# The last stage of a two-layer graph network handled two blocks at a time, with its two products on VectorE and their sum on TensorE

## The chip, the cores and the metric

One NeuronCore of a Trainium2 chip (trn2) runs the whole program. The metric is the device time of one launch in microseconds (us). The engines are named as in the profile: PE is TensorE (PEld its weight loads), DVE is VectorE, ACT is ScalarE, POOL is GpSimd, SP is SyncE, which here only starts transfers.

## What is computed

50,000 nodes with 128 features and 50,000 edges sorted by destination go through an attention layer (L0), a normalisation, a graph attention layer with 4 heads of 32 columns (L1), and a last normalisation. The change lies in the end of L1:

```
xl = (h @ W_l + b_l).reshape(n, H, C)
xr = (h @ W_r + b_r).reshape(n, H, C)
feat = leaky_relu(xl[src] + xr[dst], 0.2)
e = einsum('ehc,hc->eh', feat, att)
m = segment_max(e, dst);  p = exp(e - m[dst]);  alpha = p / segment_sum(p, dst)[dst]
out = segment_sum(alpha[:, :, None] * xl[src], dst).reshape(n, H * C) + bias
msg_n = out / max(norm(out), 1e-12)
gat_out = msg_n * norm(h) * scale
return layernorm(x + (x + gat_out))
```

Each node also has an edge to itself, whose message is its own row of `xl`.

## The kernel before

The nodes (and edges) are cut into 98 blocks of 512: 128 partitions with 4 rows ("lanes") each. Four stages run one after the other, each over the 98 blocks, as a software pipeline written out per engine. An engine's program is a loop over steps s, and in step s it works on block s minus a lag; `since(...)` waits on semaphores (counters) keep buffers safe. The stages are A (edge attention of L0), B (the dense part for the nodes, which also writes the left rows `xl_d`, the right rows `xr_d` and `x1_d` to HBM), C (edge scores and running sums of L1, which writes one row of 136 numbers for each edge position into `gat_d`: 128 sums, 4 maxima, 4 denominators) and D, the final node stage, in which the change lies.

In stage D, for one block g:

- POOL (L641) issues four indirect transfers, one for each lane, that gather the last `gat_d` row of 128 nodes each into `d.g`, a ring of 4 block buffers. The fourth block back must have released its buffer (`d.part_e`).
- DVE takes the larger of the edges' and the node's own maximum (`d_top`, L1179) and the two differences (L1196, L1197), and ACT takes their exponential (L1426).
- DVE forms the denominator and the two shares (L1168, L1170, L1185, L1187).
- POOL multiplies the gathered sums by their shares (L652, into `d.o`), DVE multiplies the node's own row by its share (L1207, into `d.o2`), DVE adds the two (L1230), POOL adds the bias row `rows[:, 6]` (L657).
- ACT squares and sums each lane (L1409) and takes the root (L1415). DVE makes the factor (L1217, L1224, L1234) and `y = o2 * factor + x1` for each lane (L1246), then the statistics (L667, L676).
- ACT takes the root of the variance (L694), DVE its inverse and the offset (L683, L687), ACT normalises the four lanes (L699), and SP stores the block. Exponential and root need different tables on ACT, so there are two table loads for each block.

SP loads the own rows (`d.xl`) one step after the gathers and `d.x1` two steps after. TensorE has no work in stage D. The programs of DVE and ACT are loops with eight blocks in one turn (`steps`), that of POOL is written out in full (`all_steps`). `d_step` of the four engines and the tiles of `d` are what the diff touches, with two more preparing instructions at the start of the program. A `Fori` turn of DVE is a branch back to L1168. In POOL's program the order for a step is: four gathers of block s, then L652 and L657 of block s-2.

Of the kernel before, what the change touches and what calls it, by code (L numbers as in the profile page):

```python
# [30 lines left out]
N_MEMSETS, N_PREP, SOFT, N_FIX = 20, 23, 10, 27  # L31
# [4 lines left out]
REACH = 2  # L36
GATHERED = 4
# [7 lines left out]
def back(blk, lag):  # L45
    return blk[0], blk[1] - lag, blk[2]
# [69 lines left out]
def build(nc, t, out):  # L116
    ctx = ExitStack()
    with ctx:
# [248 lines left out]
        d.y = tile2()  # L367
        d.res = tile2()
        d.top = sb("d_top", [P, LANES * H1])
        d.ex = [sb(f"d_ex{k}", [P, 2, LANES * H1]) for k in range(2)]  # L370
        d.diff = sb("d_diff", [P, 2, LANES * H1])
        d.dn = sb("d_dn", [P, LANES * H1])
        d.ss = sb("d_ss", [P, LANES])
        d.nrm = sb("d_nrm", [P, LANES])
        d.fac = sb("d_fac", [P, LANES])
        d.ln = stats_tiles("d_ln")
        d.go = sem("d_go")
        d.top_ready = sem("d_top_ready")
        d.diffs = sem("d_diffs")
        d.exps = sem("d_exps")  # L380
        d.shares = sem("d_shares")
        d.part_e = sem("d_part_e")
        d.part_s = sem("d_part_s")
        d.sum_es = sem("d_sum_es")
        d.o_ready = sem("d_o_ready")
        d.sq_ready = sem("d_sq_ready")
        d.nrm_ready = sem("d_nrm_ready")
        d.fac_ready = sem("d_fac_ready")
        d.y_ready = sem("d_y_ready")
        d.g_in = sem2("d_g_in")  # L390
# [19 lines left out]
        def wide(ap):  # L410
            return ap.unsqueeze(2).to_broadcast([P, LANES * H1, C1])

        def gsum(ap):
            return ap.rearrange("p (j f) -> p j f", j=LANES)[:, :, 0:P].rearrange("p j (h e) -> p j h e", e=C1)
# [25 lines left out]
        def _(eng):  # L440
# [69 lines left out]
            def d_step(s):  # L510
                g = back(s, 1)
                if active(g):
                    k = parity(g)
                    if since(g, 2):
                        eng.wait_ge(d.part_s, total(back(g, 2), 1))
                    eng.dma_start(d.xl[k], xl_d[bass.ds(at(g, W), W), :].rearrange("(p j) f -> p (j f)", p=P)).then_inc(d.xl_in[k], 16)
                g = back(s, 2)
                if active(g):
                    k = parity(g)
                    if since(g, 2):  # L520
# [1111 lines left out]
```

## Time and profile before

| | us |
|---|---|
| median of 3 runs | 4041.8 (4038.01 to 4044.09) |
| the profiled execution, its own time | 4040.63 |
| its span in the profile | 4038.8 |
| first gather of stage D, from the span's start | 3163.03 |
| stage D, from that gather to the end of the span | 875.8 |

The span is the time from the first to the last recorded instruction; the execution's own time is 1.8 us longer. A group row of the profile gives the line, engine, operation, tiles written and read, shapes and count, then the busy time in us and the mean ns of one, then the idle time of the engine just before these instructions with what ended it. A timeline row gives start, duration, engine, line, operation and count, and in brackets the idle time before it.

### The profile page before, as it was taken

Reading aid. Unit: us, or ns where it says so; the run is one execution under the profiler, and the core shown is the slowest. Engines: PE = TensorE matmul, PEld = TensorE weight load, DVE = VectorE, ACT = ScalarE, POOL = GpSimd, SP = SyncE. Lnnn points to the kernel's source line nnn. Section 1 sums busy time; section 2 is a strip of 40 time slices with the busy share of each in tenths; the row PEclk is TensorE's granted clock in tenths of the full one; section 3 lists DMA queues with packets and bytes.
Section 4 is the critical chain, followed back from the end, with each engine's and each line's share of the span. In section 5 each row is a group of like instructions: output and inputs, shape, how many; then the busy total and the mean of one; then the engine's idle time right before and its main releaser. Section 6 shows DMA issues by size and latency. Waiting matters only on the chain. (4 is left out here: it accounts for less than half of the span.)

```text
span 4038.8 us, 64773 instructions
## 1 busy us (share of the span) xinstructions
PE 1809.0 (45%) x9058; PEld 1362.1 (34%) x9058; DVE 3209.9 (79%) x13546; ACT 2272.3 (56%) x6967; POOL 2915.6 (72%) x2850
## 2 busy tenths in 40 slices
PE   5888888888698999989970000000000000000000
PEld 4766777777466666666650000000000000000000
DVE  5777777777698999989967888888888677777777
ACT  1333322333399999999963333333333476666676
POOL 5777777777477777777737777777777577777775
PEclk9999999999799999999975555555555555555555
DMA  3444444444344444444433444444444344444443
GB/s 93 135 137 137 137 137 136 136 134 135 109 150 157 149 157 157 157 152 154 155 114 112 129 127 126 130 131 122 130 131 126 96 127 118 123 120 125 119 121 109
DMA packets 267310, 530.44 MB, mean 131 GB/s; under 512 B 60381, under 2 KB 62881, under 8 KB 266929
## 3 DMA queue, kind: packets, MB, share of 16 engines
q1 hardware_dynamic: 191521, 370.97, 26.7%
q0 software_dynamic: 75408, 156.24, 15.4%
q14 instruction: 367, 3.01, 0.3%
q8 instruction: 14, 0.23, 0.0%
HBM read 318.76 MB, written 208.20 MB: 130 GB/s over the span
## 5 line engine op out<-in xcount | busy, mean ns | idle before, releaser
L611 POOL DMA_INDIRECT arena<-xl_d,srcs x392 | 390.8, 997 | 147.2 <-issue 119.3
L699 ACT ACTIVATE arena<-arena,b_ln_nbias,b_ln_rstd 128x128 f32<-128x128 f32 x1176 | 473.1, 492 | 18.0 <-DVE b_ln_nbias L687 18.0
L611 POOL DMA_INDIRECT arena<-xr_d,dsts x392 | 392.6, 1002 | 119.4 <-issue 79.5
L547 POOL DMA_INDIRECT arena<-in_x,srcs x392 | 375.5, 958 | 142.5 <-issue 141.9
L641 POOL DMA_INDIRECT arena<-gat_d,a_lasti x392 | 397.2, 1013 | 110.2 <-issue 94.1
L552 POOL DMA_INDIRECT arena<-in_x,dsts x392 | 384.6, 981 | 119.5 <-issue 97.2
L1565 PE MATMUL bank<-c_fixm,onesq 128*128 128x128 f32 x8 | 2.0, 438 | 1040.0 <-DVE c_fixt L1121 1040.0
L580 POOL DMA_INDIRECT arena<-agg_d,a_lasti x392 | 373.9, 954 | 118.6 <-issue 101.6
L1447 PE MATMUL bank<-ident,arena 128*128 128x128 f32 x1568 | 266.2, 296 | 208.6 <-DMA arena<-in_x,srcs 143.2
L1565 PEld LDWEIGHTS bank<-c_fixm,onesq 128*128 128x128 f32 x8 | 1.8, 327 | 1040.1 <-issue 1040.1
L760 DVE CUSTOM_DVE_ANT_0 arena<-bank,arena 128x129 f32<-128x129 f32 x784 | 196.8, 288 | 192.9 <-PE bank L1467 165.0
L1385 ACT ACTIVATE arena<-arena,c_soft 128x32 f32<-128x32 f32 x1568 | 342.8, 307 | 3.2
L1281 ACT ACTIVATE arena<-bank,a_take 128x128 f32<-128x128 f32 x784 | 212.8, 383 | 233.5 <-DVE a_part L800 180.7
L1377 ACT ACTIVATE c_soft<-c_gap 128x32 f32<-128x32 f32 x98 | 22.6, 230 | 462.8 <-DVE c_gap L1064 462.8
L1447 PEld LDWEIGHTS bank<-ident,arena 128*128 128x128 f32 x1568 | 184.4, 152 | 284.7 <-issue 183.7
L667 DVE BATCH_NORM_STATS2 b_ln_stats<-arena 128x6 f32<-128x128 f32 x1176 | 247.7, 273 | 12.9 <-ACT arena L699 10.2
L1466 PE MATMUL bank<-keyx,arena 128*128 128x258 f32 x784 | 251.9, 404 | 6.0 <-DVE a_soft L760 6.0
L1467 PE MATMUL bank<-keye,arena 66*128 66x258 f32 x784 | 251.0, 403 | 0.0
L1470 PE MATMUL bank<-valx,arena 128*128 128x256 f32 x784 | 248.6, 399 | 0.0
L1471 PE MATMUL bank<-vale,arena 66*128 66x256 f32 x784 | 246.2, 396 | 0.0
L591 POOL TENSOR_TENSOR arena<-arena,rows 128x512 f32<-128x512 f32 x98 | 124.6, 1271 | 156.3 <-ACT arena L699 156.0
L826 DVE SCALAR_TENSOR_TENSOR arena<-arena,a_keep 128x128 f32<-128x128 f32 x784 | 224.4, 347 | 3.0 <-DVE arena L826 1.6
(204 smaller groups left out, 6841.3 us busy)
## 6 DMA issues: line engine op xcount, KB each, us to landing
state_d<-arena SPq DMA_DIRECT2D x98, 520.0 KB
arena<-xl_d SPq DMA_DIRECT2D x196, 256.0 KB, 2.8
gat_d<-arena SPq DMA_DIRECT2D x98, 272.0 KB, 2.6
agg_d<-arena SPq DMA_DIRECT2D x98, 256.0 KB
arena<-in_xT SPq DMA_DIRECT2D x98, 256.0 KB
arena<-in_x SPq DMA_DIRECT2D x98, 256.0 KB
x_d<-arena SPq DMA_DIRECT2D x98, 256.0 KB
xl_d<-arena SPq DMA_DIRECT2D x98, 256.0 KB
```

What stands on the lines that cost most here:

```text
L547: eng.indirect_dma_start(a.xs[ring(s, GATHERED)][:, j * P:(j + 1) * P], None, t["x"][:, :], bass.IndirectOffsetOnAxis(ap=srcs[:, at_col + ...
L552: eng.indirect_dma_start(a.xd[ring(s, GATHERED)][:, j * QCOL:j * QCOL + P], None, t["x"][:, :], bass.IndirectOffsetOnAxis(ap=dsts[:, at_co ...
L580: eng.indirect_dma_start(b.agg[k][:, j * P:(j + 1) * P], None, agg_d[:, :], bass.IndirectOffsetOnAxis(ap=a.lasti[:, at_col + j:at_col + j ...
L611: eng.indirect_dma_start(buf[ring(s, GATHERED)][:, j * P:(j + 1) * P], None, tab[:, :], bass.IndirectOffsetOnAxis(ap=col[:, at_col + j:at_ ...
L641: eng.indirect_dma_start(d.g[ring(s, GATHERED)][:, j * GROW:(j + 1) * GROW], None, gat_d[:, :], bass.IndirectOffsetOnAxis(ap=a.lasti[:, at ...
L667: eng.bn_stats(ln.stats[:, j, :], src[:, j * P:(j + 1) * P]).then_inc(ln.moments, 1)
L699: eng.activation(dst[:, j * P:(j + 1) * P], src[:, j * P:(j + 1) * P], ACT.Identity, bias=ln.nbias[:, j:j + 1], scale=ln.rstd[:, j:j + 1]) ...
L1385: eng.activation(c.pv[k][:, q], c.xl[ring(g, GATHERED)][:, q], ACT.Copy, scale=so[:, i:i + 1]).then_inc(c.weighted, 1)
L1447: mm = eng.transpose(dst[:, j * P:(j + 1) * P], src[:, j * P:(j + 1) * P], ident[:, :])
L1466: eng.matmul(bank[1 + j % 2][:, 0:H0 * QCOL], a.xsT[k][:, q], keyx[:, :], start=True, stop=False)
L1467: eng.matmul(bank[1 + j % 2][:, 0:H0 * QCOL], a.ext[k][:, q], keye[:, :], start=False, stop=True).then_inc(a.keys, 1)
L1470: eng.matmul(value_bank(g, j), a.xsT[k][:, q], valx[:, :], start=True, stop=False)
```

## The change

Blocks are handled in 49 pairs (eight lanes of 128 nodes in one step). Both products are done by DVE, in place, on 128x1024 tiles (new L1181). TensorE adds them: for each half of the pair one matmul with the identity as weights and the scaled gathered rows as data, and a second one that accumulates the scaled own rows, into one PSUM bank each. Eight banks hold four pairs. ACT squares and DVE's `y` read the sum from PSUM. The last bias is added once to the left bias row and subtracted from the right bias row, so that `xl + xr` stays as it was and the shares, which sum to 1, carry it into the output. POOL only gathers, into a ring of three pair buffers: before the gathers of pair s it waits until TensorE has added pair s-3. All engines' stage D is written out in full. On SP one transfer covers a pair.

```diff
-        d.x1, d.xl = tile2(), tile2()
-        d.g = [tile(P, LANES * GROW) for _ in range(GATHERED)]
-        d.o, d.o2 = tile(), tile2()
+        d.x1, d.xl = tile2(P, 2 * W), tile2(P, 2 * W)
+        d.g = [tile(P, WIDE * GROW) for _ in range(3)]
+        d.y, d.res = tile2(P, 2 * W), tile2(P, 2 * W)
...
+        def d_bank(p, half):
+            return bank[2 * (p % 4) + half]
...
 # SP
+            for s in range(PAIRS + D_LAGS):
+                if s < PAIRS:
+                    if s >= 2:
+                        eng.wait_ge(d.added, s - 1)
+                    eng.dma_start(pair(d.xl[s % 2]), pair_rows(xl_d, s)).then_inc(d.xl_in[s % 2], 16)
+                g = s - 2
+                if 0 <= g < PAIRS:
+                    if g >= 2:
+                        eng.wait_ge(d.y_ready, WIDE * (g - 1))
+                    eng.dma_start(pair(d.x1[g % 2]), pair_rows(x1_d, g)).then_inc(d.x1_in[g % 2], 16)
+                g = s - 5
+                if 0 <= g < PAIRS:
+                    eng.wait_ge(d.applied, WIDE * (g + 1))
+                    eng.dma_start(pair_rows(out, g), pair(d.res[g % 2])).then_inc(d.out_done[g % 2], 16)
...
 # POOL
+            for s in range(PAIRS):
+                if s >= 2:
+                    eng.wait_ge(d.g_in[s % 2], WIDE * times(s - 2))
+                if s >= 3:
+                    eng.wait_ge(d.added, s - 2)
+                eng.sem_inc(d.go, 1)
+                for j in range(WIDE):
+                    n = WIDE * s + j
+                    eng.indirect_dma_start(
+                        d.g[s % 3][:, j * GROW:(j + 1) * GROW], None, gat_d[:, :],
+                        bass.IndirectOffsetOnAxis(ap=a.lasti[:, n:n + 1].bitcast(U32), axis=0),
+                    ).then_inc(d.g_in[s % 2], 16)
...
 # DVE, preparation
+            eng.tensor_tensor(rows[:, 3, :], rows[:, 3, :], rows[:, 6, :], ALU.add).then_inc(prep_dve, 1)
+            eng.tensor_tensor(rows[:, 4, :], rows[:, 4, :], rows[:, 6, :], ALU.subtract).then_inc(prep_dve, 1)
...
 # DVE, end of parts(g)
+                for i, rows_j in enumerate((result(g)[:, :, 0:P], d.xl[g % 2].rearrange("p (j f) -> p j f", j=WIDE))):
+                    part = rows_j.rearrange("p j (h e) -> p j h e", e=C1)
+                    share = jh(ex[:, i, :]).unsqueeze(3).to_broadcast([P, WIDE, H1, C1])
+                    eng.tensor_tensor(part, part, share, ALU.mult).then_inc(d.parts, 1)
...
+            for s in range(PAIRS + D_LAGS):
+                for lag, stage in ((5, scales), (1, tops), (4, sums), (4, moments), (2, parts)):
+                    if 0 <= s - lag < PAIRS:
+                        stage(s - lag)
...
 # ACT
+            for s in range(PAIRS + D_LAGS):
+                for lag, stage in ((1, d_exps), (5, d_apply), (3, d_norms), (4, d_root)):
+                    if 0 <= s - lag < PAIRS:
+                        stage(s - lag)
...
 # PE
+            for g in range(PAIRS):
+                eng.wait_ge(d.parts, 2 * (g + 1))
+                if g >= 4:
+                    eng.wait_ge(d.y_ready, WIDE * (g - 3))
+                for half in range(2):
+                    js = slice(half * LANES, (half + 1) * LANES)
+                    eng.matmul(d_bank(g, half)[:, :], ident[:, :], d.g[g % 3].rearrange("p (j f) -> p j f", j=WIDE)[:, js, 0:P], start=True, stop=False)
+                    mm = eng.matmul(d_bank(g, half)[:, :], ident[:, :], d.xl[g % 2].rearrange("p (j f) -> p j f", j=WIDE)[:, js, :], start=False, stop=True)
+                mm.then_inc(d.added, 1)
```

POOL's program in stage D before, two steps of it, with the semaphores that an instruction waits for:

```order
L641 DMA arena<-gat_d,a_lasti 128x136 [waits d_g_in_0,d_part_e]
L641 DMA arena<-gat_d,a_lasti 128x136 x3
L652 TENSOR_TENSOR arena<-arena,d_ex 128x512 [waits d_sum_es,d_shares]
L657 TENSOR_TENSOR arena<-arena,rows 128x512 [waits d_sum_es]
L641 DMA arena<-gat_d,a_lasti 128x136 [waits d_g_in_1,d_part_e]
L641 DMA arena<-gat_d,a_lasti 128x136 x3
L652 TENSOR_TENSOR arena<-arena,d_ex 128x512 [waits d_sum_es,d_shares]
L657 TENSOR_TENSOR arena<-arena,rows 128x512 [waits d_sum_es]
```

The same place in the changed program, three steps of it:

```order
L646 DMA arena<-gat_d,a_lasti 128x136 [waits d_g_in_1,d_added]
L646 DMA arena<-gat_d,a_lasti 128x136 x7
L646 DMA arena<-gat_d,a_lasti 128x136 [waits d_g_in_0,d_added]
L646 DMA arena<-gat_d,a_lasti 128x136 x7
L646 DMA arena<-gat_d,a_lasti 128x136 [waits d_g_in_1,d_added]
L646 DMA arena<-gat_d,a_lasti 128x136 x7
```

The two tensor operations are gone from POOL, and its first gather of each step now waits for `d_added`, the count of TensorE's sums, where it waited for its own earlier product.

DVE's program in stage D before, part of a step:

```order
L1168 TENSOR_TENSOR d_dn<-arena,d_ex 128x16 [waits d_shares,d_exps]
L1170 TENSOR_TENSOR d_dn<-d_dn,d_ex 128x16 [waits d_shares]
L1179 TENSOR_TENSOR d_top<-arena,selfs 128x16 [waits d_diffs,d_g_in_1]
L1185 RECIPROCAL d_dn<-d_dn 128x16 [waits d_shares]
L1187 TENSOR_TENSOR d_ex<-d_ex,d_dn 128x32 [waits d_shares]
L1196 TENSOR_TENSOR d_diff<-arena,d_top 128x16 [waits d_exps,d_top_ready]
L1197 TENSOR_TENSOR d_diff<-selfs,d_top 128x16
L1207 TENSOR_TENSOR arena<-arena,d_ex 128x512 [waits d_sq_ready,d_y_ready,d_xl_in_0,d_shares]
L683 RECIPROCAL d_ln_rstd<-d_ln_sd 128x4 [waits d_ln_root,d_ln_moments,d_ln_applied]
L1217 TENSOR_SCALAR d_fac<-d_nrm 128x4 [waits d_y_ready,d_nrm_ready]
L687 SCALAR_TENSOR_TENSOR d_ln_nbias<-d_ln_mv,d_ln_rstd 128x4 [waits d_ln_ready]
L1224 RECIPROCAL d_fac<-d_fac 128x4 [waits d_fac_ready]
```

And in the changed program, from the end of one step into the next (`moments` ends with L1213, `parts` is L1169 to L1181, `scales` L1219 and L1221, `tops` L1159 to L1162; after these the step goes on with `sums`, L1187 to the eight L1200, and with `moments`, the eight L1208 and eight L1213):

```order
L1213 BN_AGGR d_mv<-d_stats 128x2 [waits d_ready,d_moments]
L1213 BN_AGGR d_mv<-d_stats 128x2 x7
L1169 TENSOR_TENSOR d_dn<-arena,d_ex 128x32 [waits d_shares,d_exps]
L1171 TENSOR_TENSOR d_dn<-d_dn,d_ex 128x32 [waits d_shares]
L1173 RECIPROCAL d_dn<-d_dn 128x32 [waits d_shares]
L1175 TENSOR_TENSOR d_ex<-d_ex,d_dn 128x64 [waits d_shares]
L1181 TENSOR_TENSOR arena<-arena,d_ex 128x8x128 [waits d_xl_in_0,d_shares]
L1181 TENSOR_TENSOR arena<-arena,d_ex 128x1024
L1219 RECIPROCAL d_rstd<-d_sd 128x8 [waits d_applied,d_root]
L1221 SCALAR_TENSOR_TENSOR d_nbias<-d_mv,d_rstd 128x8 [waits d_ready]
L1159 TENSOR_TENSOR d_top<-arena,selfs 128x32 [waits d_exps,d_tops,d_g_in_0]
L1161 TENSOR_TENSOR d_diff<-arena,d_top 128x32 [waits d_tops]
```

The products, of pair s-2, are now the last thing of a step, and the wait for the gathered rows of pair s-1 (`d_g_in`, L1159) stands near the head of one.

## Rows read from the trace of the kernel before

**Rows 1.** Windows of stages C and D: stretch, us; busy PE, PEld, DVE, ACT, POOL; PEclk; DMA.
```profile
2900.00:3000.00 100.00, 0.00 (x0) 0.00 (x0) 84.67 (x204) 38.00 (x172) 76.79 (x77) 0.50 0.44 131
...
3600.00:3800.00 200.00, 0.00 (x0) 0.00 (x0) 149.59 (x598) 140.33 (x391) 146.76 (x138) 0.50 0.42 123
```
**Rows 2.** Timeline of stage D, one period of POOL and what DVE does in it.
```profile
3608.28 0.99 POOL L641 DMA_INDIRECT arena<-gat_d,a_lasti  x1
...
3610.57 0.14 DVE L1168 TENSOR_TENSOR d_dn<-arena,d_ex 128x16 f32<-128x16 f32 x1
...
3611.61 0.17 DVE L1197 TENSOR_TENSOR d_diff<-selfs,d_top 128x16 f32<-128x16 f32 x1
3611.86 0.69 DVE L1207 TENSOR_TENSOR arena<-arena,d_ex 128x512 f32<-128x512 f32 x1
3612.07 1.30 POOL L641 DMA_INDIRECT arena<-gat_d,a_lasti  x1 [0.30 <-issue]
...
3613.38 1.06 POOL L652 TENSOR_TENSOR arena<-arena,d_ex 128x512 f32<-128x512 f32 x1
3614.55 0.69 DVE L1230 TENSOR_TENSOR arena<-arena 128x512 f32<-128x512 f32 x1 [1.60 <-POOL arena L652]
...
3615.32 1.26 POOL L657 TENSOR_TENSOR arena<-arena,rows 128x512 f32<-128x512 f32 x1 [0.88 <-DVE arena L1230]
3615.41 2.17 DVE L1246 SCALAR_TENSOR_TENSOR arena<-arena,d_fac 128x128 f32<-128x128 f32 x4
...
3616.73 0.99 POOL L641 DMA_INDIRECT arena<-gat_d,a_lasti  x1
...
3617.61 0.87 DVE L667 BATCH_NORM_STATS2 d_ln_stats<-arena 128x6 f32<-128x128 f32 x4
...
3618.66 0.38 DVE L676 BATCH_NORM_AGGREGATE d_ln_mv<-d_ln_stats 128x2 f32<-128x6 f32 x4 [0.18 <-DVE d_ln_stats L667]
```
**Rows 3.** The same, cut so that the first of the four L1246 stands alone.
```profile
3623.86 1.32 DVE L1246 SCALAR_TENSOR_TENSOR arena<-arena,d_fac 128x128 f32<-128x128 f32 x1
```
**Rows 4.** Waits in the last 959 us: who waited for whom, total, times, longest.
```profile
DVE d_dn L1168 <- issue: 40.3, 10, 4.3
```
**Rows 5.** Groups by shape in the last 959 us.
```profile
L1415 ACT ACT_TABLE_LOAD x97 | 124.5, 1283 | 7.6
...
L1102 DVE TENSOR_TENSOR arena<-c_aged,arena 128x128 f32<-128x128 f32 x32 | 9.3, 292 | 1.1
```
**Rows 6.** Timeline: stage D begins; its first gather, the block's fourth gather, DVE's first instruction.
```profile
3163.03 0.97 POOL L641 DMA_INDIRECT arena<-gat_d,a_lasti  x1 [2.13 <-DMA gat_d<-c_fixo,fix_idx]
...
3166.80 0.94 POOL L641 DMA_INDIRECT arena<-gat_d,a_lasti  x1 [0.30 <-issue]
...
3169.43 0.17 DVE L1179 TENSOR_TENSOR d_top<-arena,selfs 128x16 f32<-128x16 f32 x1 [9.79 <-DMA arena<-gat_d,a_lasti]
```
**Rows 7.** Timeline of PE early in stage A; one fp32 matmul is two records.
```profile
40.13 1.12 PE L1447 MATMUL bank<-ident,arena 128*128 128x128 f32 x4 [8.77 <-DMA arena<-in_x,srcs]
...
41.04 1.07 PE L1466 MATMUL bank<-keyx,arena 128*128 128x258 f32 x2
...
41.90 1.07 PE L1467 MATMUL bank<-keye,arena 66*128 66x258 f32 x2
...
44.45 0.60 PE L1466 MATMUL bank<-keyx,arena 128*128 128x258 f32 x2
...
44.88 0.60 PE L1467 MATMUL bank<-keye,arena 66*128 66x258 f32 x2
```
**Rows 8.** Timeline of PE in stage B, at full clock: two 128x512 matmuls, then the next.
```profile
1699.84 1.98 PE L1533 MATMUL bank<-arena,w 128*128 128x512 f32 x4
1701.66 1.95 PE L1542 MATMUL bank<-wlr,arena 128*128 128x128 f32 x16
```
**Rows 9.** DMA issues in the last 959 us: KB each, median us to landing.
```profile
out<-arena SPq DMA_DIRECT2D x98, 256.0 KB, 2.8
```

More of the change, by code:

```diff
@@ L36 @@
 REACH = 2
+PAIRS, WIDE = BLOCKS // 2, 2 * LANES
 GATHERED = 4
@@ new lines, in scales @@
+            def scales(g):
+                eng.wait_ge(d.root, g + 1)
+                if g >= 2:
+                    eng.wait_ge(d.applied, WIDE * (g - 1))
+                eng.reciprocal(d.rstd[g % 2][:, :], d.sd[:, :]).then_inc(d.ready, 1)
+                eng.wait_ge(d.ready, 2 * g + 1)
+                eng.scalar_tensor_tensor(out=d.nbias[g % 2][:, :], in0=d.mv[g % 2][:, :, 0], scalar=-1.0, in1=d.rstd[g % 2][:, :],
+                                         op0=ALU.mult, op1=ALU.mult).then_inc(d.ready, 1)
@@ L1433, in _, with d_exps, d_norms @@
-            steps(eng, D_LAGS, d_step)
+            def d_exps(g):
+                eng.wait_ge(d.tops, 3 * g + 3)
+                if g >= 2:
+                    eng.wait_ge(d.parts, 2 * (g - 1))
+                eng.activation(d.ex[g % 2][:, :, :], d.diff[:, :, :], ACT.Exp).then_inc(d.exps, 1)
+            def d_norms(g):
+                eng.wait_ge(d.added, g + 1)
+                if g >= 1:
+                    eng.wait_ge(d.norms, g)
+                for j in range(WIDE):
+                    o = d_bank(g, j // LANES)[:, (j % LANES) * P:(j % LANES + 1) * P]
+                    n = WIDE * g + j
+                    if n >= LANES:
+                        eng.wait_ge(d.squares, n - LANES + 1)
+                    eng.activation(d.sq[:, (j % LANES) * P:(j % LANES + 1) * P], o, ACT.Square, accum_out=d.ss[:, j:j + 1]).then_inc(d.squares, 1)
+                eng.wait_ge(d.squares, WIDE * (g + 1))
+                if g >= 2:
+                    eng.wait_ge(d.facs, 3 * (g - 1))
+                eng.activation(d.nrm[g % 2][:, :], d.ss[:, :], ACT.Sqrt).then_inc(d.norms, 1)
@@ new lines, in d_root, with d_apply @@
+            def d_root(g):
+                eng.wait_ge(d.moments, 2 * WIDE * (g + 1))
+                if g >= 1:
+                    eng.wait_ge(d.ready, 2 * g)
+                eng.activation(d.sd[:, :], d.mv[g % 2][:, :, 1], ACT.Sqrt, bias=epsq[:, 0:1]).then_inc(d.root, 1)
+            def d_apply(g):
+                eng.wait_ge(d.ready, 2 * (g + 1))
+                if g >= 2:
+                    eng.wait_ge(d.out_done[g % 2], times(g - 2))
+                for j in range(WIDE):
+                    q = slice(j * P, (j + 1) * P)
+                    eng.activation(d.res[g % 2][:, q], d.y[g % 2][:, q], ACT.Identity,
+                                   bias=d.nbias[g % 2][:, j:j + 1], scale=d.rstd[g % 2][:, j:j + 1]).then_inc(d.applied, 1)
```

282 lines of the change are left out of this document (88 added, 194 removed).

## The prediction

> **What bounds the kernel now.** Stage D takes 875.8 of the 4038.8 us of the span, and the change touches nothing else of any weight, so I read that stage. First the windows: in the middle of stage D no engine is full. POOL is busy 146.8 of 200 us, DVE 149.6, ACT 140.3, PE not at all, and TensorE's granted clock is at its lower level, 1.2 GHz [rows 1]. A stage in which nobody is full is bound by a chain of waits, so next comes the timeline of one period [rows 2]. POOL's first gather of a block starts at 3608.28 and that of the next block at 3616.73: 8.45 us. In between stand four gathers at about 1.25 us each (0.95 us and 0.30 us of issue; three pitches from 3163.03 to 3166.80 [rows 6]), L652 for 1.06 us, a wait of 0.88 us for DVE's addition L1230, and L657 for 1.26 us. POOL is never free to run ahead: its two tensor operations and the wait between them cost 3.4 us of every block, and this sum is the period. DVE and ACT wait for POOL in it.
>
> Two things more are to be seen. When POOL and DVE meet, one of them stands: the first L1246 took 1.32 us [rows 3] beside L657, where the three behind it took (2.17 - 1.32)/3 = 0.28 us [rows 2]. And the gather at 3612.07 took 1.30 us instead of 0.94, since DVE's L1207 ran until 3612.55 [rows 2]. DVE's loop turn costs too: ten waits of about 4 us for the instruction at the head of the loop [rows 4]. 98 periods of 8.45 make 828 us; the turns, filling and emptying are the other 48.
>
> **The change, part by part.** POOL loses both tensor operations and the wait: eight gathers cost 8 x 1.25 = 10.0 us for a pair, where two blocks cost 16.9. The loop turns vanish, as the programs are written out.
>
> DVE's step for a pair, from the first instruction of `tops` to the end of `parts`: ten small operations (seven of the kind took 3610.57 to 3611.78, 0.17 us each [rows 2]; they are twice as wide now), 2.0 us; eight `y` at 0.28 us behind a first of 0.35, 2.3 us; statistics and their aggregation, 1.43 us for four lanes (3617.61 to 3619.04 [rows 2]), 2.6 us for eight; two products. A 128x1024 product is in no row. From 128x128, 0.292 us [rows 5], to 128x512, 0.69 us [rows 2], an element costs 1.04 ns, which gives 0.69 + 0.53 = 1.22 us; two of 512 would be 1.38. I take 1.2, so 2.4 us for both. Sum: 9.3 us. `scales` adds 0.4 us in front of `tops`. So DVE is busy 9.7 us for a pair. ACT is busy 140.3 x 8.45/200 = 5.9 us for a block [rows 1], of which two table loads are 2.57 [rows 5]; for a pair that is 2 x 3.4 + 2.6 = 9.3 us. All three could run at about 10 us.
>
> They can't, because of what the change adds: the ring of three buffers is released by TensorE. Follow it round. Before the gathers of pair s, POOL waits for pair s-3 to be added. The products of s-3 are the last thing in the DVE step whose head is `tops` of s-2. So, from `tops` of s-2:
>
> - DVE's step to the end of the products: 9.3 us.
> - TensorE's four matmuls of 128x512. At full clock two take 1.82 us [rows 8], so four 3.6. In the rows of stage A, a 128x258 matmul takes 0.86 us from start to start after an idle time, and 0.43 later [rows 7]; four at the lower clock are 7.0 us. PE started there at 40.13 after 8.8 us of idleness, still ran at half speed at 41.90, and at full speed from 44.45, about 4 us after the start. Here PE idles some 8 us for each pair, so each burst should begin at half speed and end at full: in 4 us it does 4/7 of the work, and the rest takes 3/7 x 3.6 = 1.5. With two hand-overs of 0.1 us: 5.7 us. Bounds: 3.6 and 7.2.
> - Eight gathers until they have landed: seven pitches and the 2.63 us from the fourth gather's start to DVE's first instruction [rows 6]: 11.4 us.
> - Gathers that meet a long DVE operation. By 3612.07 a gather is held until the operation ends. Two products of 1.2 us beside two gathers: 1.1 us. Bounds: 0, and a whole product for each, 2.4.
>
> Sum: 9.3 + 5.7 + 11.4 + 1.1 = 27.5 us, after which `tops` of pair s can start. That is two pairs, so the period is **13.75 us** for a pair, against 16.9 before (17.9 with the turns). POOL can't start pair s+1 sooner than 10 to 11 us behind s, so the periods should alternate, about 11.5 and 16. DVE's 9.7 and ACT's 9.3 us fit into the shorter one. Here POOL stands some 3 us for each pair.
>
> What else is in the chain's neighbourhood. SP waits for the same `d_added` before the own rows of pair s and issues `x1`, then the store, behind it; a 512 KB transfer should take under 4 us to land, as one of 256 KB takes 2.8 [rows 9] at a DMA share of 0.42 [rows 1]. The own rows are needed two steps (27 us) after their buffer is released, `x1` about 12 us after its issue: covered. ACT's squares of s-3 wait for the same sum; in the shorter period they start 2 us late, into 4 us of ACT's idleness. The two preparing instructions (128x128, 0.29 each [rows 5]) stand before POOL's first gather: 0.6 us. Stages A, B and C keep their instructions: nothing.
>
> The sum, against the profiled execution: first gather at 3163.0; `tops` of pair 0 11.4 later, at 3174.4; four intervals at POOL's pace with some stretching, 42; 44 at 13.75, 605; then the emptying behind the last `tops`: two DVE steps 19, PE 6, squares and root 4, DVE's `y` and statistics 5.5, root and scales 1, the last eight normalisations 3.3 and the store 3: 42. That is 3863, with 0.6 for the preparation and 1.8 for what lies around the span (4040.6 against 4038.8) 3866. The median of the runs shown is 1.2 above the profiled one: 3867.
>
> By the Trainium skill's page "SBUF — State Buffer" (section "SBUF: two separate sides"), VectorE and GpSimd share one pair of SBUF ports as an exclusive lock, for the whole instruction, and the loser fully blocks. This speaks against the change, for it moves the longest two-input operations to DVE while POOL only writes gathers. By that rule the stretch would be the same 1.1 us if POOL gets the lock between two DVE instructions, and the first rival below if it doesn't. The trace so far has the first: 1.30 us for one gather, not more.
>
> **The rivals.**
>
> - DVE starves the gathers (slower). If a gather had to wait until a whole run of DVE instructions is over, gathers and a DVE step could not overlap: 9.7 + 11.4 + 0.2 = 21.3 us for a pair, and 3174.4 + 48 x 21.3 + 42 + 2 = 4241. For it: the held gather at 3612.07. Against it: in stage C DVE is busy 84.7 of 100 us, yet 77 gathers took 76.8, 1.00 each [rows 1]. It decides against the change from a period of 17.7 us on, when the chain of 27.5 has grown by 8. Chance 4%.
> - The ring doesn't bind, and POOL's own pace does, 10.4 us: 3174.4 + 48 x 10.4 + 44 = 3718. It would need the products or the sum to come much sooner than they stand in the program. 3%.
> - The lighter ring: TensorE at full clock all through (3.6 for 5.5) and no stretching. 24.5 us, a period of 12.25: 3801. For it: PE works a third of the time. Against it: each burst follows some 8 us of idleness. 13%.
> - The heavier ring: lower clock to the end (+1.5), stretching 2.4 (+1.3), dearer products (+0.4), gathers that land 1.4 later behind the 1.5 MB that SP starts at the same moment. 32 us, 16.0: 3966. 10%.
>
> **How the numbers follow.** The forecast has 70%, its time 3867 us, 4.3% less. The range runs over the two other rings without their last corners: 3800 to 3945. A change below 0.2% (8 us) can't be told from none. Slower is the first rival, 4%; between there is 1%; faster holds the rest, 95%.
>
> **What would show it.** In the changed profile: POOL's L646 has idle time of some 3 us for each pair, ended by PE (bank, L1560) and not by "issue"; POOL's first gathers are 27 to 28 us apart over two pairs; L1159 waits for the gathers; L1181 means about 1.2 us and L1200 0.35, since POOL's L657 is gone; PE has 392 records of 128x512 with mean lengths between the two clocks. It would be wrong if L646 never waits for PE (the ring is free), if DVE or ACT run without gaps, or if the mean gather goes beyond 1.3 us (the first rival).

## The result, and the profile after

The changed kernel takes 3934.4 us (median of 4 runs, 3929.6 to 3940.9), the kernel before 4042.2 beside it: a ratio of 0.9736, 95% interval 0.9722 to 0.9751, so 2.6% less. The forecast was 3867 with a range from 3800 to 3945. Direction and range held; the gain is 108 us where 175 were forecast.

The windows of the same stretch of stage D as in [rows 1], for the kernel after; columns as there, with GB/s last:

```profile
3600.00:3800.00 200.00, 76.69 (x104) 29.50 (x104) 110.53 (x469) 103.64 (x354) 105.88 (x108) 0.66 0.48 145
```

POOL is busy 105.9 of 200 us, DVE 110.5, ACT 103.6: every engine has become lighter, and none is near full. The stage is still a chain of waits. The waits since 3150 us (engine, line, what it waited for: total, times, longest) name the links, with TensorE's in the groups further down:

```profile
POOL arena L646 <- issue: 329.7, 387, 12.4
DVE d_top L1159 <- DMA arena<-gat_d,a_lasti: 289.2, 36, 14.8
```

TensorE waits for the products, the gathers wait, `tops` waits for the gathers: the ring of three buffers. POOL's wait is printed as "issue"; 387 times 0.30 us are the usual gap between two gathers (116 us), and nearly all of the other 214 us are the wait for the ring, which shows no releaser. The groups since 3150 us (count, busy us, mean ns, idle before):

```profile
L646 POOL DMA_INDIRECT arena<-gat_d,a_lasti x392 | 388.9, 992 | 333.1 <-issue 329.7 <-DMA gat_d<-c_fixo,fix_idx 2.1 <-DMA arena<-gat_d,a_lasti 1.2
L1559 PE MATMUL bank<-arena,ident 128*128 128x512 f32 x196 | 170.5, 967 | 464.1 <-DVE arena L1181 464.1
L1560 PE MATMUL bank<-arena,ident 128*128 128x512 f32 x196 | 146.6, 841 | 0.0
L1181 DVE TENSOR_TENSOR arena<-arena,d_ex 128x1024 f32<-128x1024 f32 x98 | 115.9, 1224 | 1.9 <-DVE d_ex L1175 0.2
L1200 DVE SCALAR_TENSOR_TENSOR arena<-bank,d_fac,arena 128x128 f32<-128x128 f32 x392 | 105.8, 344 | 1.7
```

Now the time. The first gather, and `tops` of the first and the last pair, from the timelines (start, duration, engine, line, operation, idle before and what ended it):

```profile
3167.74 0.97 POOL L646 DMA_INDIRECT arena<-gat_d,a_lasti  x1 [2.12 <-DMA gat_d<-c_fixo,fix_idx]
...
3179.20 0.19 DVE L1159 TENSOR_TENSOR d_top<-arena,selfs 128x32 f32<-128x32 f32 x1 [14.84 <-DMA arena<-gat_d,a_lasti]
...
3893.11 0.19 DVE L1159 TENSOR_TENSOR d_top<-arena,selfs 128x32 f32<-128x32 f32 x1 [12.23 <-DMA arena<-gat_d,a_lasti]
```

The start lies 4.7 us behind [rows 6]. It is set ahead of stage D, which the change touches only by its two preparing instructions; among the changed kernel and its variants this start lies between 3162.69 and 3170.07. `tops` follows 11.46 us behind the first gather (forecast 11.4), and 38.7 us from the last `tops` to the end of the span of 3931.8 (forecast 42). Between them lie 713.9 us, where 647 were forecast: 48 intervals of 14.87. **The miss is the period**, the time from one `tops` to the next. It isn't one period, though. Three more of the `tops` rows cut the stage up:

```profile
3223.01 0.19 DVE L1159 TENSOR_TENSOR d_top<-arena,selfs 128x32 f32<-128x32 f32 x1
...
3371.96 0.19 DVE L1159 TENSOR_TENSOR d_top<-arena,selfs 128x32 f32<-128x32 f32 x1 [11.36 <-DMA arena<-gat_d,a_lasti]
...
3619.37 0.19 DVE L1159 TENSOR_TENSOR d_top<-arena,selfs 128x32 f32<-128x32 f32 x1 [1.01 <-DMA arena<-gat_d,a_lasti]
```

The ramp's four intervals end at 3223.01: 43.8 us (forecast 42). The 18 in the middle, to 3619.37, take 247.4 us: 13.74 each, the forecast to a hundredth. The 9 before and the 17 behind alternate between about 9.3 and 22.5, and take 148.9 + 273.7 = 422.7 us: 16.26 each. The excess of these 26 over 13.75 is 65 us, nearly the whole miss of 67.

One short and one long interval of that kind, link by link. DVE, TensorE, POOL and SyncE (SPq) from 3276.80 to 3309.09:

```profile
3276.80 0.19 DVE L1159 TENSOR_TENSOR d_top<-arena,selfs 128x32 f32<-128x32 f32 x1 [11.72 <-DMA arena<-gat_d,a_lasti]
...
3283.62 2.36 DVE L1181 TENSOR_TENSOR arena<-arena,d_ex 128x1024 f32<-128x1024 f32 x2 [0.21 <-DVE d_ex L1175]
...
3286.03 2.08 PE L1559 MATMUL bank<-arena,ident 128*128 128x512 f32 x2 [17.36 <-DVE arena L1181]
...
3291.07 1.02 PE L1560 MATMUL bank<-arena,ident 128*128 128x512 f32 x2
...
3292.90 0.94 POOL L646 DMA_INDIRECT arena<-gat_d,a_lasti  x1 [11.27 <-issue]
3294.14 1.96 POOL L646 DMA_INDIRECT arena<-gat_d,a_lasti  x1 [0.31 <-issue]
...
3301.90 0.37 SPq L525 DMA_DIRECT2D arena<-xl_d  x1
3302.31 0.47 SPq L530 DMA_DIRECT2D arena<-x_d  x1
3302.64 0.95 POOL L646 DMA_INDIRECT arena<-gat_d,a_lasti  x1 [0.30 <-issue]
3302.82 0.47 SPq L534 DMA_DIRECT2D out<-arena  x1
...
3309.09 0.19 DVE L1159 TENSOR_TENSOR d_top<-arena,selfs 128x32 f32<-128x32 f32 x1 [12.64 <-DMA arena<-gat_d,a_lasti]
```

The products end at 3285.98, 9.2 us behind `tops`. (The next pair's `tops` follows at 3286.23; the long interval runs from there to 3309.09.) TensorE works to 3292.09, 6.1 us. The first gather starts 0.8 us later. The eighth starts at 3302.64, 9.74 behind the first, in which 1.0 is a gather that took 1.96 beside the second product. It has landed only at 3309.09: **6.45 us**, where [rows 6] had 2.63. (Over the 15 intervals longer than 15.6 us behind the ramp the mean is 6.0, from 3.3 to 6.9.) At the eighth gather's very start SyncE begins three transfers of 512 KB. The windows of these microseconds (stretch, us, busy PE, PEld, DVE, ACT, POOL, clock, DMA share, GB/s):

```profile
3304.00:3306.00 2.00, 0.00 (x0) 0.00 (x0) 0.00 (x0) 0.00 (x0) 1.70 (x2) 0.62 0.98 287
3306.00:3308.00 2.00, 0.00 (x0) 0.00 (x0) 0.00 (x0) 0.00 (x0) 1.39 (x3) 0.50 1.01 367
```

The DMA engines are full from 3304 to 3308, where the stage's window above has 0.48. By the Trainium skill's page "SBUF — State Buffer" (section "SBUF: two separate sides") the door for DMA transfers peaks at about 436 GB/s in one direction; the 367 here, loads and a store together, are 84% of that.

In the even part the same links read 9.05, 5.7, 0.8, 8.74 and 2.59 us, from 3509.90 to 3536.77:

```profile
3509.90 0.19 DVE L1159 TENSOR_TENSOR d_top<-arena,selfs 128x32 f32<-128x32 f32 x1 [4.71 <-DMA arena<-gat_d,a_lasti]
...
3516.53 2.42 DVE L1181 TENSOR_TENSOR arena<-arena,d_ex 128x1024 f32<-128x1024 f32 x2
...
3523.62 1.02 PE L1560 MATMUL bank<-arena,ident 128*128 128x512 f32 x2
3524.67 0.37 SPq L525 DMA_DIRECT2D arena<-xl_d  x1
...
3525.44 0.94 POOL L646 DMA_INDIRECT arena<-gat_d,a_lasti  x1 [3.16 <-issue]
...
3534.18 0.94 POOL L646 DMA_INDIRECT arena<-gat_d,a_lasti  x1 [0.30 <-issue]
...
3536.77 0.19 DVE L1159 TENSOR_TENSOR d_top<-arena,selfs 128x32 f32<-128x32 f32 x1 [3.52 <-DMA arena<-gat_d,a_lasti]
```

Here the burst starts before the first gather and is over when the last one starts. When two releases by TensorE lie 9.8 us apart, as at 3292.09 and 3301.86, the second burst meets the eighth gather, for eight gathers take as long. The long interval grows by the collision, the short one stays at DVE's 9.3, and the releases come again 9.8 us apart.

What starts and ends the alternation isn't tested, but one thing stands beside both of its turns. The second gather of pairs 15, 29 and 43 starts late, 5.38, 2.26 and 1.29 us behind the end of the first instead of 0.30. The even part begins at pair 15, and the alternation comes back behind pair 29. Pair 29's pause:

```profile
3566.32 0.94 POOL L646 DMA_INDIRECT arena<-gat_d,a_lasti  x1 [3.13 <-issue]
...
3568.13 1.65 DVE L1208 BATCH_NORM_STATS2 d_stats<-arena 128x6 f32<-128x128 f32 x8
3569.52 0.94 POOL L646 DMA_INDIRECT arena<-gat_d,a_lasti  x1 [2.26 <-issue]
...
3571.44 2.36 DVE L1181 TENSOR_TENSOR arena<-arena,d_ex 128x1024 f32<-128x1024 f32 x2
```

It is over before DVE's products begin. It sits at the 114th, 226th and 338th gather of the stage, every 112 gathers, in all kernels of this document with pairs, and in the kernel before too (1.57 to 1.68 us there). What it is stays open.

### The profile page after: what moved, and what is told of

Read it like the earlier page. It is cut to its first block and busy times, and to the rows that moved or that the text cites. A ratio compares the mean times of both kernels' runs of the same rounds, so it can differ in the third digit from the quotient of the medians.

```text
span 3931.8 us, 60778 instructions
## 1 busy us (share of the span) xinstructions
PE 2081.7 (53%) x9450; PEld 1453.6 (37%) x9450; DVE 3006.7 (76%) x12862; ACT 2081.5 (53%) x6720; POOL 2685.2 (68%) x2654
## 3 DMA queue, kind: packets, MB, share of 16 engines
q0 software_dynamic: 75408, 156.24, 15.6%
## 5 line engine op out<-in xcount | busy, mean ns | idle before, releaser
L646 POOL DMA_INDIRECT arena<-gat_d,a_lasti x392 | 388.9, 992 | 333.1 <-issue 329.7
L1559 PE MATMUL bank<-arena,ident 128*128 128x512 f32 x196 | 170.5, 967 | 464.1 <-DVE arena L1181 464.1
L1559 PEld LDWEIGHTS bank<-arena,ident 128*128 128x128 f32 x196 | 54.2, 305 | 555.7 <-DVE arena L1181 476.8
L658 DVE BATCH_NORM_STATS2 b_ln_stats<-arena 128x6 f32<-128x128 f32 x1176 | 248.0, 274 | 13.5 <-ACT arena L690 10.6
```

Source lines behind the costliest of these rows:

```text
L646: eng.indirect_dma_start(d.g[s % 3][:, j * GROW:(j + 1) * GROW], None, gat_d[:, :], bass.IndirectOffsetOnAxis(ap=a.lasti[:, n:n + 1].bitca ...
L658: eng.bn_stats(ln.stats[:, j, :], src[:, j * P:(j + 1) * P]).then_inc(ln.moments, 1)
L1559: eng.matmul(d_bank(g, half)[:, :], ident[:, :], d.g[g % 3].rearrange("p (j f) -> p j f", j=WIDE)[:, js, 0:P], start=True, stop=False)
```

## The experiments

The ratios are to the kernel before on the same chip: 4036.2 us beside the fourth buffer, the early products, SyncE's order and the warmed TensorE; 4042.8 beside the two edits together and the cut products; 4039.5 beside the other four.

**A fourth buffer in the ring.** The test of the theory itself.

```diff
-        d.g = [tile(P, WIDE * GROW) for _ in range(3)]
+        d.g = [tile(P, WIDE * GROW) for _ in range(4)]
-                if s >= 3:
-                    eng.wait_ge(d.added, s - 2)
+                if s >= 4:
+                    eng.wait_ge(d.added, s - 3)
...
```

The cut lines put `s % 4` and `g % 4` for the buffer wherever `% 3` stood.

> The changed kernel with a ring of four pair buffers for the gathered rows instead of three. Theory (the chain through the ring sets the period: DVE step to the end of the products 9.2 us, TensorE 5.9, POOL restart 0.8, gathers and landing 11.4 to 16): with four buffers that chain of 28 to 32 us covers three pairs, 9.3 to 10.7 us each, so POOL's own pace of 10 to 11 us binds; 48 x (14.87 - 11) = 185 us less than 3934, so about 3750, and the gathers never wait for TensorE. Rival (the period is set by DMA transfers or by DVE and POOL holding each other, and the ring wait only hides it): 3900 to 3934, with POOL's idle time moved elsewhere.

Measured: 3738.3 us (3732.2 to 3738.7), ratio 0.9257, interval 0.9241 to 0.9272. The mean interval between `tops` is 10.84 us. The group of the gathers since 3150 us:

```profile
L646 POOL DMA_INDIRECT arena<-gat_d,a_lasti x392 | 389.7, 994 | 138.6 <-issue 133.1 <-DMA arena<-gat_d,a_lasti 3.0 <-DMA gat_d<-c_fixo,fix_idx 2.1
```

Of 333 us of idle time 139 are left, 118 of which are the 0.30 between gathers and 12 the three pauses. The ring was the bound, and one more buffer gives 196 us, nearly twice what the change gave.

**The products ahead of `y` and the statistics.** The same ring with a shorter DVE link.

```diff
-                for lag, stage in ((5, scales), (1, tops), (4, sums), (4, moments), (2, parts)):
+                for lag, stage in ((5, scales), (1, tops), (2, parts), (4, sums), (4, moments)):
```

> The changed kernel, ring of three, but DVE does the shares and the two products of pair s-2 directly after the maxima of pair s-1, ahead of the sums and statistics. No work is added or removed. Theory (ring chain): the chain loses the 5.3 us of sums and moments, 27.6 becomes 22.3, the period 11.2 us; about 48 x 3.6 = 170 us less, 3760. Rival (DVE's or ACT's total work, or the transfers, set the period): within 10 us of 3934.

Measured: 3828.8 us (3820.0 to 3832.9), ratio 0.9479, interval 0.9463 to 0.9495; the mean interval is 12.89. Direction right, size missed: 25.8 us for two pairs, 3.5 more than expected. The timelines of POOL, DVE and SyncE show where, in an ordinary long interval:

```profile
3501.68 0.37 SPq L525 DMA_DIRECT2D arena<-xl_d  x1
...
3502.42 0.94 POOL L646 DMA_INDIRECT arena<-gat_d,a_lasti  x1 [0.30 <-issue]
...
3508.80 0.19 DVE L1159 TENSOR_TENSOR d_top<-arena,selfs 128x32 f32<-128x32 f32 x1 [6.71 <-DMA arena<-gat_d,a_lasti]
```

The eighth gather starts at 3502.42, 0.74 us behind SyncE's burst, and lands 6.38 us after its start. The 16 long intervals have 6.4 on the mean, 3.8 more than the 2.6 in quiet. The shorter ring alternates nearly all the time (9.7 and 16.8), and so its gathers meet the burst in nearly every second interval.

**SyncE in another order: `x1` and the store first, the own rows last.** It takes two of three transfers away from the moment of release.

```diff
             for s in range(PAIRS + D_LAGS):
-                if s < PAIRS:
-                    if s >= 2:
-                        eng.wait_ge(d.added, s - 1)
-                    eng.dma_start(pair(d.xl[s % 2]), ...
...
+                if s < PAIRS:
+                    if s >= 2:
+                        eng.wait_ge(d.added, s - 1)
+                    eng.dma_start(pair(d.xl[s % 2]), ...
```

> The changed kernel, but SP starts the loads of x1 and the store of a step before the load of the own rows, so that they no longer stand behind the wait for TensorE's sum and no longer start as one burst of 1.5 MB. Theory (the alternating phases of 16 us are longer than the even ones of 14 because that burst meets the last gather of a pair, which lands 6.4 us after its start instead of 2.6): landing stays below 4 us, mean period 13.9 to 14.3, so 30 to 50 us less than 3934, 3885 to 3905. Rival (the alternation itself costs, whatever the transfers do): 3925 to 3940 and the same alternation of 9.3 and 22.5 us.

Measured: 3889.9 us (3887.7 to 3892.1), ratio 0.9637, interval 0.9620 to 0.9653; the mean interval is 14.08. The two intervals of the alternating parts fell from 32 to about 29 us together. The end of one long interval:

```profile
3292.43 0.94 POOL L646 DMA_INDIRECT arena<-gat_d,a_lasti  x1 [0.30 <-issue]
...
3292.81 0.37 SPq L534 DMA_DIRECT2D arena<-xl_d  x1
...
3296.78 0.19 DVE L1159 TENSOR_TENSOR d_top<-arena,selfs 128x32 f32<-128x32 f32 x1 [9.97 <-DMA arena<-gat_d,a_lasti]
```

Only the own rows now start at the eighth gather, and it lands in 4.35 us instead of 6.45. That is the latest of the 15 long intervals, which run from 2.46 to 4.35 with a mean of 3.4; the expectation had all of them below 4. By this, 40 to 45 of the 67 us (by the ratios and by the medians) are the collision with `x1` and the store.

**Nearly no `x1` and no stores.** The kernel leaves out 47 of 49 loads of `x1` and 47 of 49 stores, so its output is not that of the others; only its times are used.

```diff
-                if 0 <= g < PAIRS:
-                    if g >= 2:
-                        eng.wait_ge(d.y_ready, WIDE * (g - 1))
+                if 0 <= g < 2:
                     eng.dma_start(pair(d.x1[g % 2]), ...
...
-                if 0 <= g < PAIRS:
+                if PAIRS - 2 <= g < PAIRS:
                     eng.wait_ge(d.applied, WIDE * (g + 1))
...
```

The cut lines take away the waits of DVE and ACT for these transfers.

> The changed kernel without most of SP's transfers in stage D: x1 is loaded for the first two pairs only and reused, and only the last two pairs are stored, so this leaves out 47 loads and 47 stores of 512 KB and most of the output. Theory (late landing of the last gather is contention with SP's burst of 1.5 MB): the last gather of each pair lands 2.5 to 3.5 us after its start, the mean period is 13.8 to 14.1 us, 3885 to 3895. Rival (the late landing has another cause, or the alternation costs by itself): 3925 or more, and 6 us from the last gather's start to the maxima in the alternating phases.

Measured: 3894.8 us (3892.2 to 3895.4), ratio 0.9640, interval 0.9624 to 0.9656; mean interval 14.05. Leaving the transfers out gives no more than moving them. Here an eighth gather that starts at 3297.20 has landed at 3299.81:

```profile
3297.20 0.94 POOL L644 DMA_INDIRECT arena<-gat_d,a_lasti  x1 [0.30 <-issue]
...
3299.81 0.19 DVE L1157 TENSOR_TENSOR d_top<-arena,selfs 128x32 f32<-128x32 f32 x1 [8.35 <-DMA arena<-gat_d,a_lasti]
```

2.61 us, the number of the prediction. It is so in 7 of the 15 long intervals (2.50 to 2.63); the others have 3.2 to 4.3, where 2.5 to 3.5 was expected, and the mean is 3.3 where the changed kernel had 6.0. The own rows are still loaded at TensorE's release: in one of the late ones (3.69 us) their transfer starts 0.75 us ahead of the eighth gather. The alternation is there too (about 19 against 9.2 to 10.6): the burst makes the long interval longer, but it doesn't make the alternation. In the interval shown, the two intervals that end there, 28.5 us from 3271.33, are 9.2 to the products' end, 6.6 to TensorE's, 0.8 for the hand-over, 9.3 for the gathers and 2.6. Against the forecast's 27.5 that is TensorE +1.0, the hand-overs +0.7, the stretch -0.5 and DVE -0.1.

**TensorE kept at work before its burst.** Eight matmuls of 128x512 on `selfs`, into the bank that the sum then overwrites, ahead of the wait for the products. They add work and leave the output as it is.

```diff
             for g in range(PAIRS):
-                eng.wait_ge(d.parts, 2 * (g + 1))
...
+                if g >= 1:
+                    for _ in range(8):
+                        eng.matmul(d_bank(g, 0)[:, :], ident[:, :], selfs[:, 0:W // 16, :]..., start=True, stop=True)
+                eng.wait_ge(d.parts, 2 * (g + 1))
...
```

> The changed kernel with eight more matmuls of 128x512 for each pair, on constant data, into the bank that the pair's sum then overwrites, issued while TensorE waits for the products. They add work to the output's computation that changes nothing in it. Theory (TensorE's burst of 5.7 us stands in the ring chain and starts at the lower clock): the sum's four matmuls take 3.6 us, the chain loses 2.1 us, the period 1.05, some 30 to 50 us less: 3885 to 3905. If the added 7 us of matmuls are still under way when the products come, it is 0 to 30 us. Rival (TensorE is covered): 3934 within 5.

Measured: 3913.7 us (3903.3 to 3919.0), ratio 0.9688, interval 0.9671 to 0.9705; mean interval 14.63. Two bursts with the products ahead of them, from the timelines of DVE and TensorE (L1559 is here the added work, L1563 and L1564 the sum):

```profile
3285.64 2.36 DVE L1181 TENSOR_TENSOR arena<-arena,d_ex 128x1024 f32<-128x1024 f32 x2
...
3290.64 1.02 PE L1563 MATMUL bank<-arena,ident 128*128 128x512 f32 x2
...
3293.21 1.02 PE L1564 MATMUL bank<-arena,ident 128*128 128x512 f32 x2
...
3309.03 2.08 PE L1563 MATMUL bank<-arena,ident 128*128 128x512 f32 x2 [7.92 <-DVE arena L1181]
```

And TensorE's granted clock, the third number from the end, in the windows of the two bursts:

```profile
3290.00:3294.00 4.00, 4.00 (x10) 1.71 (x9) 0.00 (x0) 0.00 (x0) 3.01 (x4) 1.00 0.50 171
3309.00:3311.00 2.00, 1.97 (x3) 0.94 (x4) 1.83 (x11) 1.94 (x4) 0.00 (x0) 0.50 0.00 0
```

In the alternating parts the warming missed the burst that counts. The burst at 3309.03 releases the gathers that end a long interval. The added work had been over for 7.9 us, and it began at 1.2 GHz again; these bursts take 5.8 us on the mean, where the changed kernel has 6.1. Before the other burst the added work was still under way when the products ended at 3288.00, so that the sum started at 3290.64. It ran at 2.4 GHz, but was ready at 3294.23, 6.2 us behind the products, hardly sooner than the 6.6 of the changed kernel (3295.29 to 3301.86). What fell most was the landing: 5.2 us on the mean of 20 long intervals, where 15 had 6.0, since SyncE's burst now starts within 0.3 us ahead of the eighth gather and 0.6 us behind it, where it started 0.7 to 2 us ahead. The expectation had 0 to 30 us for added work that is still under way when the products come. The 21 us are thus no measure of the clock's share; no run isolates it.

**The kernel before, with the loop written out.** The line shown is DVE's; SyncE's and ACT's loops of stage D are changed in the same way.

```diff
-            steps(eng, D_LAGS, d_step)
+            all_steps(D_LAGS, d_step)
...
```

> The kernel before, with stage D of DVE, ACT and SP written out in full as in the changed kernel and nothing else altered. Theory (each of DVE's 11 loop turns puts some 3 us into the chain): about 33 us less than before, 4005. Rival (the turns are hidden, or the longer program costs as much in instruction loads): within 8 us of before.

Measured: 3986.2 us (3985.2 to 3986.9), ratio 0.9868, interval 0.9851 to 0.9884: 53 us, 19 more than expected. In POOL's periods each of ten turns had cost some 3.2 us (about 10.9 and 9.2 for two blocks, where two have 16.9), together 32, as expected. The other 21 come from the periods between the turns, which fell from mostly 8.4 or 8.5 to mostly 8.1. Why they fell wasn't looked into.

**The kernel before, with the bias folded in.**

```diff
+            eng.tensor_tensor(rows[:, 3, :], rows[:, 3, :], rows[:, 6, :], ALU.add).then_inc(prep_dve, 1)
+            eng.tensor_tensor(rows[:, 4, :], rows[:, 4, :], rows[:, 6, :], ALU.subtract).then_inc(prep_dve, 1)
...
-                    eng.wait_ge(d.sum_es, total(g, 1))
-                    eng.tensor_tensor(lanes(d.o2[k]), lanes(d.o2[k]), rows[:, 6:7, :]..., ALU.add).then_inc(d.o_ready, 1)
...
```

> The kernel before with one part of the change alone: the last bias folded into the left and right rows, so that POOL's bias addition L657 goes and ACT's squares follow DVE's addition directly; blocks, loops, POOL's product and DVE's addition stay. Theory (POOL's program is the period, and L657 with the wait for DVE's addition ahead of it is 2.1 of its 8.45 us): 6.4 to 6.6 us for a block, 98 x 1.9 = 185 us less, 3850 to 3870, more than the whole change brought. Rival (only L657's own 1.26 us go): 98 x 1.26 = 123 us less, 3913.

Measured: 3864.2 us (3864.0 to 3864.5), ratio 0.9566, interval 0.9551 to 0.9582. **This one part alone is worth 175 us, 67 more than the whole change.** The gather is no longer behind L657, and with it POOL's wait for DVE's addition falls away. POOL's timeline, two blocks:

```profile
3605.76 1.06 POOL L652 TENSOR_TENSOR arena<-arena,d_ex 128x512 f32<-128x512 f32 x1 [0.17 <-DVE d_ex L1184]
3606.97 1.26 POOL L641 DMA_INDIRECT arena<-gat_d,a_lasti  x1 [0.15 <-issue]
...
3612.24 1.06 POOL L652 TENSOR_TENSOR arena<-arena,d_ex 128x512 f32<-128x512 f32 x1 [0.26 <-DVE d_ex L1184]
...
3622.51 1.05 POOL L652 TENSOR_TENSOR arena<-arena,d_ex 128x512 f32<-128x512 f32 x1 [4.05 <-DVE d_ex L1184]
```

6.48 us for a block instead of 8.45, with 10.3 at this turn of the loop.

**Both together, on the kernel before.** The two diffs above.

> The kernel before with two edits together: the bias folded into the left and right rows (alone it gave 3864, with 6.4 to 6.5 us per block and 10.2 at each turn of the loop of eight blocks) and the stage's blocks written out without a loop (alone it gave 53 us). Theory, that the two gains are independent, since the turn's 3.8 us come 12 times and are not touched by the fold: 3864 - 12 x 3.8 = 3818, between 3805 and 3830. Rival, that at 6.4 us per block the queue of gathers is the bound and has slack to make up for a turn: 3850 to 3864. The changed kernel's 3934 would then be beaten by the order of before with one of its own parts, by 70 us or by 116.

Measured: 3813.7 us (3811.1 to 3815.7), ratio 0.9430, interval 0.9414 to 0.9446. That is 229 us less than the kernel before beside it, and the two gains alone were 53 and 175: they are independent.

**Four buffers, early products and SyncE's order together.** The diffs of the first three.

> The changed kernel with a ring of four pair buffers, the products ahead of the sums, and SP's order x1, store, own rows. Theory (with four buffers POOL's pace binds, 10.84 us for a pair as measured, of which 10.0 are gathers): the chain no longer touches it, the products meet fewer gathers or as many, so 10.2 to 10.9 us, 3705 to 3742. Rival (something else, DVE's 9.7 us with its waits, is what holds the ring of four): slower than 3738.

Measured: 3738.5 us (3736.7 to 3743.0), ratio 0.9259, interval 0.9244 to 0.9274. The fourth buffer alone gave the same. POOL's gathers, since 3150 us:

```profile
L646 POOL DMA_INDIRECT arena<-gat_d,a_lasti x392 | 398.6, 1017 | 131.7 <-issue 127.5 <-DMA arena<-gat_d,a_lasti 2.1 <-DMA gat_d<-c_fixo,fix_idx 2.1
```

398.6 + 131.7 = 530 us for 49 pairs, 10.8 each: POOL stops for nothing but the 0.30 us between gathers and the three pauses (11 us here). Once the ring isn't the bound, a shorter ring gives nothing.

**Four buffers, each product cut into four.**

```diff
-                    eng.tensor_tensor(part, part, share, ALU.mult).then_inc(d.parts, 1)
+                    for c0 in range(0, WIDE, 2):
+                        eng.tensor_tensor(part[:, c0:c0 + 2], part[:, c0:c0 + 2], share[:, c0:c0 + 2], ALU.mult).then_inc(d.parts, 1)
...
```

The cut lines are those of the fourth buffer, and the counts that ACT and TensorE wait for.

> The changed kernel with four ring buffers, and each of the two products cut into four of 256 elements (eight VectorE instructions for a pair in place of two; nothing is left out). Theory, that a gather's issue on POOL is held until the VectorE instruction that it collides with ends: the longest hold falls from 1.2 to about 0.35 us, so the mean of a gather falls from 0.994 to 0.95 to 0.97, the period of 10.84 to about 10.5, and the time from 3738 to 3715 to 3730. Rival, that the gather is slowed by the amount of VectorE's product work and not by its instruction: the mean stays at 0.99 and the time at 3735 to 3745. Second rival, that a gather waits for a gap in VectorE's work: the pieces follow each other without one, and nothing changes either; it is told from the first by a single gather that still lasts 1.5 us or more beside a row of pieces.

Measured: 3731.4 us (3729.2 to 3735.2), ratio 0.9231, interval 0.9216 to 0.9246, which just touches that of the uncut kernel on another chip (0.9241 to 0.9272). The time lies 1.4 us above the expected range, and 7 us of gain aren't clear of the spread. The profile tells more:

```profile
L646 POOL DMA_INDIRECT arena<-gat_d,a_lasti x392 | 378.0, 964 | 136.2 <-issue 132.0 <-DMA arena<-gat_d,a_lasti 2.1 <-DMA gat_d<-c_fixo,fix_idx 2.1
L1182 DVE TENSOR_TENSOR arena<-arena,d_ex 128x256 f32<-128x256 f32 x392 | 136.1, 418 | 1.9 <-DVE d_ex L1175 0.2
```

The mean gather fell from 0.994 to 0.964 us and the mean interval from 10.84 to 10.52, as expected; the longest gather of the stage takes 1.21 us. The pieces follow each other without a gap, and yet the gathers pass: here a gather is held by the one instruction that it meets.

## Why the prediction was right, and where it wasn't

**The bound: right.** The prediction had a chain of four links that goes once round for two pairs, with POOL idle in it. A fourth buffer, which touches nothing but the ring, took the mean interval from 14.87 to 10.84 us, near POOL's own pace of 10.4. The second rival's condition, that POOL's pace decides, is what the fourth buffer makes; it was priced at 3718 and gives 3738.

**The links, each by itself: nearly right.** DVE's step took 9.05 to 9.2 us for 9.3; L1181 1.224 for 1.2; L1200 0.344 for 0.35; the mean gather 0.992, where 1.00 in stage C was the argument against starving; TensorE's burst 5.3 to 6.8 for 5.5, 5.7 on the mean of the even part and 6.1 in the long intervals. In the middle of the stage the sum came out at 27.5 for two pairs. That it did so to a hundredth is luck, as two of its terms were off against each other there: the hand-over from TensorE to POOL is 0.8 us and not 0.1, and the gathers of the even part lost 0.5 us to the products on the mean, where 1.1 was counted.

**The step that failed: "seven pitches and the 2.63 us from the fourth gather's start to DVE's first instruction".** The 2.63 was read at the beginning of the stage, where SyncE's transfers were over (a DMA share of 0.25 and 0.26 from 3166 to 3170 us in the kernel before), and used for every turn. The landing measured 2.59 in the even part and 6.45 in the long interval shown. Of the 32.3 us of a long and a short interval there, against 27.5, the landing explains 3.8; TensorE's burst +0.6, the hand-overs +0.7, and -0.1 each for DVE and the stretch make the rest. That landing meets SyncE's burst was seen, but stood in a rival as one of four mishaps (+1.4 us), while the text asked of the transfers only whether they are in time themselves. It didn't ask whom they delay. The order of SyncE (-45 us) and the run without most transfers (-40) show it: the mean landing of the long intervals fell from 6.0 to 3.4 and 3.3. The rest, some 25 us, has no run of its own. An estimate from the traces gives 11 of them to the own rows' transfer, which still meets the gather: 15 long intervals, each 0.7 us above the 2.6 of quiet. In the one interval of that run that was taken apart, two intervals were still 1.0 us too long by TensorE's burst and the hand-over, so the others are most likely these two. That is argued and not shown; the warmed TensorE doesn't settle it.

**The alternation: right in kind, wrong in size.** 11.5 and 16 were forecast, since POOL couldn't start a pair sooner than 10 to 11 us behind the last. What came is 9.3 and 22.5, or hardly any alternation. POOL takes its 10 us, but the short interval isn't POOL's: its gathers were issued while the long one's last landed, so DVE, at 9.3, is the bound in it. The prediction took the split for harmless because the sum of the two was fixed. It isn't: the split decides when the second burst comes, and with it the sum.

**The first rival, DVE starves the gathers, is false** with these operations: the mean of 0.992 us says so, and eight DVE pieces without a gap let the gathers through. By the Trainium skill's page "SBUF — State Buffer" (section "SBUF: two separate sides") the loser of the shared ports blocks for the whole instruction, and a VectorE operation with two SBUF inputs takes part in this only against a GpSimd operation that reads SBUF; the prediction left this condition out. The trace agrees with the blocking in the uncut kernel (1.96 us beside the second product, instead of 0.94) and in the cut one (1.21 at most beside pieces of 0.42). The products do have two SBUF inputs, and the indices of a gather lie in SBUF (`a_lasti`); whether it is this reading that makes the gathers wait, no run here shows. With the early products one gather started 2.26 us late while both products ran, which could be taken for a gather that stands through both. It is the pause of the 226th gather, which the changed kernel has with no product beside it (3569.52, above).

**The sign by which the ring would show** was wrong in one point: L646's wait is printed as "issue" and not with TensorE's L1560. Whoever had gone by that line would have taken the ring to be free. The releases at TensorE's ends, 0.8 us ahead of POOL's starts, and the fourth buffer show what it is.

**What the prediction didn't look at** is what each part of the change is worth alone. Its own reading had it: 3.4 us of every block were POOL's two operations and the wait between them. The bias folded in takes away 1.26 us of work and 0.88 of waiting, and needs nothing else: 175 us. With the loop written out as well, the kernel before reaches 3813.7. Pairs, products on DVE and the sum on TensorE, with a ring of three, then *cost* 121 us against that; with four buffers they give 75 (by the medians, from different chips). The gain of the whole, 108 us, is a good edit and a bad ring.

## What to carry to other kernels

When a buffer ring becomes the bound, count it round once, and price the landing of its last transfer with the transfers that the same event releases: a semaphore that frees a buffer often starts a burst on another queue. Before shortening such a ring link by link, try one buffer more: here it gave 196 us where the shorter DVE link gave 106 and SyncE's order 45, and with it the other two gave nothing. And cut a change with several parts into its parts: the cheapest one alone beat the whole.

## What the runs showed of the hardware

- An indirect gather of POOL landed 2.5 to 2.7 us after its start in quiet, up to 4.35 with one 512 KB transfer starting beside it (SyncE's other order), and 5.8 to 6.9 with three (the changed kernel, once the alternation has settled), at a DMA share of 0.98 to 1.01.
- After a wait for TensorE, SyncE's next transfer starts 0.03 to 0.04 us behind TensorE's end (3524.64 to 3524.67), POOL's next gather 0.80 us (to 3525.44).
- A gather that meets a 128x1024 VectorE product takes up to 2.0 us instead of 0.94; beside pieces of 128x256, 1.21 at most. The pieces cost 2.78 us for eight, the two whole products 2.37.
- TensorE's burst of four fp32 matmuls of 128x512 took 3.6 us where it had been at work until then, and 5.2 to 6.8 in the changed kernel, after 2.5 to 29.3 us of idleness. At 3286.03 it began at a granted clock of 0.50, which is 1.2 GHz (2.08 us for two records), and ended at 1.00, 2.4 GHz (1.02).
- POOL's 114th, 226th and 338th gather of stage D started 1.3 to 5.9 us behind the end of the one before, instead of 0.30, in each of the eight kernels with pairs; in the kernel before it was 1.6 to 1.7. The cause is open.
